# Two graph layers on one core: bank clears to ScalarE, a quarter of the value products to GpSimd, and a new order of layer 1

## What was changed

The clear of the three sum banks goes from TensorE (three matmuls with zeros) to ScalarE (one activation with scale 0 over the banks); only the first stage keeps the matmuls. The product of values and exponentials for tiles 12 to 15 of a stage goes from VectorE to GpSimd, which does it two stages of gathers later, between gather 11 and gather 12. The two picks of a start value become one VectorE operation with an accumulator each instead of a product and a reduction. Three selections use a tensor-tensor form with a broadcast operand in place of a tensor-scalar form. Class numbers are loaded into registers once in a stage. Three semaphores of weight loads become one. The loops of ScalarE, VectorE and TensorE have a new order.

```diff
             def attention(k):
+                if not 0 <= k < NC:
+                    return
...
+            def rows3(c):
+                if not 0 <= c < C:
+                    return
+                ge(pool, S["ag_done"], CT * c)
+                pool.wait_ge(S["ex_ready"], c + 1)
+                j = c % 2 * CT + 12
+                g.tensor_tensor(R[:, 3, :, :, 0:HD], KV[:, j:j + 4, D:2 * D].rearrange("p t (h d) -> p t h d", d=HD),
+                                EX[:, c % 2, 12:16, :].unsqueeze(3).to_broadcast([P, 4, H, HD]),
+                                ALU.mult).then_inc(S["r3_ready"], 1)
...
-                        if j % 4 == 0:
-                            ge(pool, S["r_ready"], G4 * (c - 2) + j // 4 + 1)
+                        if j % 4 == 0 and j < 12:
+                            ge(pool, S["r_ready"], 3 * (c - 2) + j // 4 + 1)
+                        if j == 12:
+                            ge(pool, S["r3_ready"], c - 1)
                         pool.indirect_dma_start(KV[:, par * CT + j, :], None, kv_tab,
...
-                        if j == 3 and 0 <= c - 4 < NC:
+                        if j == 3:
                             attention(c - 4)
+                        if j == 11:
+                            rows3(c - 2)
...
+            def zero_b(c):                                   # ScalarE
+                if not 1 <= c < C:
+                    return
+                act.wait_ge(S["ag_added"], 3 * c)
+                A_(SUMS_B[:, :, 0:AW], ones[:, 0:1].unsqueeze(2).to_broadcast([P, 3, AW]), ACT.Copy, scale=0.0
+                   ).then_inc(S["z_ready"], 1)
...
             def exps(c):
-                ge(act, S["r_ready"], G4 * (c - 1))
+                ge(act, S["r_ready"], 3 * (c - 1))
+                ge(act, S["r3_ready"], c - 1)
...
-                V.tensor_scalar(ends[:, 0, :], sel_t[:, :], F1s[:, P - 1:P], None, ALU.mult).then_inc(S["ends_ready"], 1)
+                V.tensor_tensor(ends[:, 0, :], sel_t[:, :], F1s[:, P - 1:P].to_broadcast([P, CT]), ALU.mult).then_inc(S["ends_ready"], 1)
...
             def pick_start(k, at_):
-                link(V.tensor_tensor(pick[:, k, :], bank(2)[:, at_:at_ + CT], sel_t[:, :], ALU.mult))
-                link(V.tensor_reduce(start[:, k:k + 1], pick[:, k, :], AX.X, ALU.add))
+                link(V.scalar_tensor_tensor(pick[:, k, :], bank(2)[:, at_:at_ + CT], 1.0, sel_t[:, :], ALU.mult, ALU.mult,
+                                            accum_out=start[:, k:k + 1]))
...
-            def zero_b(c):                                   # TensorE
-                ge(pe, S["ag_added"], 3 * c)
-                for r in range(3):
-                    mm(SUMS_B[:, r, 0:AW], zb[:, 0:P], zb[:, 0:AW], start=True, stop=True, skip_group_check=True)
...
             def sums(c, j):
-                    pe.wait_ge(S["r_ready"], G + 1)
+                    if k < 3:
+                        pe.wait_ge(S["r_ready"], 3 * c + k + 1)
+                    else:
+                        pe.wait_ge(S["r3_ready"], c + 1)
                     pe.wait_ge(S["rden_ready"], G + 1)
+                    if k == 0:
+                        ge(pe, S["z_ready"], c)
...
```

TensorE's loop after (before, sums of two stages were spread singly between the other steps, as the listing above shows):

```diff
             for c in range(-1, C + 5):
+                queries(c + 1, 0)
+                queries(c + 1, 1)
+                logits_across(c)
+                down(c - 4, 0)
+                attention_across(c - 3)
+                to_heads(c, 0)
+                sums(c - 1, 0)
+                sums(c - 1, 1)
+                sums(c - 1, 2)
+                output(c - 3)
+                to_tiles(c, 0)
+                sums(c - 1, 3)
+                down(c - 4, 1)
+                to_heads(c, 1)
+                queries(c + 1, 2)
+                queries(c + 1, 3)
+                to_tiles(c, 1)
+                sums(c - 1, 4)
...
+                sums(c - 1, 8)
+                max_by_edge(c)
+                queries(c + 1, 4)
+                norm_across(c - 3)
+                queries(c + 1, 5)
+                sums(c - 1, 9)
+                sums(c - 1, 10)
+                sums(c - 1, 11)
+                up(c - 3, 0)
+                sums(c - 1, 12)
...
+                sums(c - 1, 15)
+                queries(c + 1, 6)
+                queries(c + 1, 7)
+                carry(c)
+                up(c - 3, 1)
```

VectorE's loop after:

```diff
             for c in range(-1, C + 5):
+                logits(c, 0)
+                backward_carry(c - 1)
+                logits(c, 1)
+                products(c, 2)
+                minus_mean(c - 4)
+                stats2(c - 5)
+                backward(c - 1)
+                products(c, 3)
+                late_classes(c - 2)
+                norm2(c - 5)
+                carry_diff(c - 1)
+                rescale(c - 2)
+                minus_max(c - 1)
+                logits(c, 2)
+                products(c, 4)
+                logits(c, 3)
+                products(c, 5)
+                rows(c - 1, 0)
+                logits(c, 4)
+                carry_diag(c - 1)
+                logits(c, 5)
+                add_b(c - 2, 0)
+                products(c, 6)
+                add_b(c - 2, 1)
+                logits(c, 6)
+                add_b(c - 2, 2)
+                products(c, 7)
+                inverse_sums(c - 3)
+                logits(c, 7)
+                rows(c - 1, 1)
+                rows(c - 1, 2)
+                forward_ends(c)
+                forward_carry(c)
+                forward_starts(c)
+                products(c + 1, 0)
+                products(c + 1, 1)
+                residual(c - 3)
+                forward(c)
+                backward_ends(c)
+                stats1(c - 3)
```

More of the change, by code:

```diff
@@ L273, in gnn_two_layers @@
             loc_ready loc_st brk_ready brk_st lw_tr lw_ready head_tr rows8 masks_ready
-            w0_in wkv_in wq_in wso_in bias_in rows_in final_in cols_in  w_done wst_ready  m_ready  b1_ready
+            weights_in wso_in bias_in rows_in final_in cols_in  w_done wst_ready  m_ready  b1_ready
             rowp   acc_clear q_ux_clear
@@ L281, in gnn_two_layers @@
             cd_ready c_exp csel_ready cdiag_ready cs_done fac_ready df_ready ex_ready ab_ready a1_ready r_ready rden_ready
-             ag_done ag_added scaled
+             ag_done ag_added scaled r3_ready z_ready
              f_rd f_att f_ap f_at f_wo f_y  f_mv  f_rs f_nm f_n1 f_np f_nt f_up f_relu     f_2
@@ L324, in _ @@
             q(Xs[0:NREST, NFULL, :], a["x"][P * NFULL:N, :]).then_inc(x_in[NPIECE - 1], 16)
-            q(W0, w_view(a["L0_gnn_W"])).then_inc(S["w0_in"], 16)
+            q(W0, w_view(a["L0_gnn_W"])).then_inc(S["weights_in"], 16)
             sp.wait_ge(S["conv_a"], 1)
@@ L337, in _ @@
             q(WST, w_view(a["L1_gnn_Wskip"])).then_inc(S["wso_in"], 16)
-            q(WKV[:, :, 0:D], w_view(a["L1_gnn_Wk"])).then_inc(S["wkv_in"], 16)
-            q(WKV[:, :, D:2 * D], w_view(a["L1_gnn_Wv"])).then_inc(S["wkv_in"], 16)
+            q(WKV[:, :, 0:D], w_view(a["L1_gnn_Wk"])).then_inc(S["weights_in"], 16)
+            q(WKV[:, :, D:2 * D], w_view(a["L1_gnn_Wv"])).then_inc(S["weights_in"], 16)
             with nc.allow_non_contiguous_dma(reason="columns of at most 1024 numbers"):
@@ L366, in _ @@
             q(row_qm[:, D:2 * D], a["L1_gnn_bo"].partition_broadcast(P)).then_inc(S["bias_in"], 16)
-            q(WQM[:, :, 0:D], w_view(a["L1_gnn_Wq"])).then_inc(S["wq_in"], 16)
+            q(WQM[:, :, 0:D], w_view(a["L1_gnn_Wq"])).then_inc(S["weights_in"], 16)
             sp.wait_ge(S["tabs"], 1)
@@ L523, in _ @@
                                                 ).then_inc(landed[(par * CT + j) // 2], 16)
-                        if j == 3 and 0 <= c - 4 < NC:
+                        if j == 3:
                             attention(c - 4)
-                elif 0 <= c - 4 < NC:
+                        if j == 11:
+                            rows3(c - 2)
+                else:
                     attention(c - 4)
+                    rows3(c - 2)
         @block.scalar
@@ L707, in _ @@
             for c in range(-1, C + 5):
+                norm1(c - 4)
                 edge_to_node(c - 2, 3)
+                carry_exp(c - 1)
+                norm1_across(c - 4)
+                node_to_edge(c, 3)
                 exps(c - 1)
+                edge_to_node(c - 1, 0)
+                relus(c - 4, 0)
+                denominators(c - 1, 0)
                 node_to_edge(c + 1, 0)
-                carry_exp(c - 1)
-                denominators(c - 1, 0)
-                relus(c - 4, 0)
+                node_to_edge(c + 1, 1)
                 denominators(c - 1, 1)
-                edge_to_node(c - 1, 0)
+                factors(c - 1)
+                relus(c - 4, 1)
+                node_to_edge(c + 1, 2)
+                zero_b(c - 1)
+                attention_across(c - 3)
                 denominators(c - 1, 2)
-                node_to_edge(c + 1, 1)
-                factors(c - 1)
+                edge_to_node(c - 1, 1)
```

(120 more changed lines are left out.)

## What the kernel has to compute

```python
h = jnp.maximum(_layernorm(x), 0.0)
q, k, v = (h @ Wq + bq), (h @ Wk + bk), (h @ Wv + bv)        # 8 heads of 32
logits = jnp.sum(q[dst] * k[src], axis=-1) / np.sqrt(HD)
m = segment_max(logits, dst)
ex = jnp.exp(logits - m[dst])
denom = segment_sum(ex, dst)
out = segment_sum(v[src] * (ex / denom[dst])[..., None], dst) + (h @ Wskip + bskip)
x1 = _layer_norm(h + out @ Wo + bo, g1, be1)
x = x + _layer_norm(x1 + relu(x1 @ W1 + b1) @ W2 + b2, g2, be2)
```

## Baseline

| | before |
|---|---|
| median of 3 runs, us | 1362.87 |
| lowest, highest, us | 1359.02, 1363.84 |
| profiled execution, us | 1360.31 |
| its span, us | 1358.5 |
| TensorE busy | 1086.6 us (80%) |
| VectorE busy | 886.4 us (65%) |
| GpSimd busy | 856.5 us (63%) |
| ScalarE busy | 547.8 us (40%) |

### One profiled run, no edit

One profiled execution on the slowest core, in us unless ns is written; L12 is line 12 of the kernel. 1 busy time (PEld: TensorE's weight loads), 2 busy tenths in 40 slices (PEclk: granted clock), 3 DMA queues, 4 the chain that ended last, 5 costly groups with the idle time before them and its releaser, 6 DMA issues.

```text
span 1358.5 us, 22074 instructions
## 1 busy us (share of the span) xinstructions
PE 1086.6 (80%) x5442; PEld 794.8 (59%) x5442; DVE 886.4 (65%) x2353; ACT 547.8 (40%) x1500; POOL 856.5 (63%) x885
## 2 busy tenths in 40 slices
PE   1178778778867877833768999999999999999996
PEld 0156545545544554512445777777777777777875
DVE  7728444444444444323877898888889888888962
ACT  3101111111111111112455567667666766766652
POOL 2477777777777777617457565766676666576600
PEclk9779778778778788876788899999999999999999
DMA  8373444444444454429666677777777777777600
GB/s 257 104 209 111 147 152 140 147 154 138 144 151 146 137 153 150 130 77 289 189 205 198 192 224 218 225 224 218 224 223 222 224 223 220 213 224 221 184 17 20
DMA packets 104559, 239.20 MB, mean 176 GB/s; under 512 B 18159, under 2 KB 51291, under 8 KB 104442
## 3 DMA queue, kind: packets, MB, share of 16 engines
q0 software_dynamic: 53504, 164.28, 40.5%
q1 hardware_dynamic: 50938, 73.51, 17.3%
HBM read 212.81 MB, written 24.92 MB: 175 GB/s over the span
## 4 chain that ended last, share of the span: by engine, by line
POOL 27%; PE 26%; issue 18%; DMA 17%; DVE 9%; ACT 1%; SPq 1%; POOLq 1%; DVEq 0%; ACTq 0%
POOL gather_region L521 24%; PE ps L1343 12%; DMA gather_region<-h_tab,src_e 10%; PE ps L1371 4%; PE ps L1375 3%; DMA gather_region<-kv_tab,src_e 3%; POOL slot_region L506 2%; DMA final_region<-q_tab 2%; DVE wide_region L901 1%; POOL gather_region L497 1%; PE ps L1531 1%; PE ps L1590 1%; PE ps L1358 1%; DVE wide_region L1056 1%; DMA wide_region<-in_L_gnn_Wq 1%
## 5 line engine op out<-in xcount | busy, mean ns | idle before, releaser
L521 POOL DMA_INDIRECT gather_region<-kv_tab,src_e x416 | 416.3, 1001 | 269.1 <-DVE wide_region L1167 119.7
L497 POOL DMA_INDIRECT gather_region<-h_tab,src_e x416 | 399.1, 959 | 144.5 <-issue 90.2
L1343 PE MATMUL ps<-gather_region,wide_region 128*128 128x256 f32 x832 | 260.3, 463 | 100.7 <-DMA gather_region<-h_tab,src_e 96.6
L1343 PEld LDWEIGHTS ps<-gather_region,wide_region 128*128 128x128 f32 x832 | 182.7, 232 | 165.8 <-issue 138.0
L1531 PE MATMUL ps<-wide_region,slot_region 128*128 128x264 f32 x832 | 260.6, 413 | 4.4 <-issue 3.5
L1465 PE MATMUL ps<-final_region,slot_region 128*128 x1248 | 186.1, 285 | 62.1 <-DMA final_region<-q_tab 31.8
L1056 DVE TENSOR_TENSOR wide_region<-gather_region,ps 128x512 f32<-128x512 f32 x208 | 141.9, 682 | 88.4 <-DMA gather_region<-kv_tab,src_e 50.8
L1465 PEld LDWEIGHTS ps<-final_region,slot_region 128*128 128x128 bf16 x1248 | 123.2, 100 | 122.7 <-issue 82.6
L1531 PEld LDWEIGHTS ps<-wide_region,slot_region 128*128 128x128 f32 x832 | 136.2, 193 | 23.6 <-issue 9.8
L1063 DVE TENSOR_REDUCE logits<-wide_region 128x16 f32<-128x512 f32 x208 | 140.1, 674 | 0.2
L621 ACT ACTIVATE wide_region<-iota_j,loc_e 128x128 f32<-128x128 f32 x416 | 131.9, 393 | 0.1
(11 more groups left out here) (294 smaller groups left out, 1290.5 us busy)
## 6 DMA issues: line engine op xcount, KB each, us to landing
final_region<-q_tab SPq DMA_DIRECT2D x78, 187.5 KB
slot_region<-loc_lin SPq DMA_DIRECT2D x26, 512.0 KB, 6.6
gather_region<-h_tab,src_e POOLq DMA_INDIRECT x416, 3.7
gather_region<-kv_tab,src_e POOLq DMA_INDIRECT x416, 4.3
kv_tab<-slot_region SPq DMA_DIRECT2D x25, 250.0 KB
ux_tab<-slot_region SPq DMA_DIRECT2D x25, 250.0 KB
final_region<-ux_tab SPq DMA_DIRECT2D x25, 250.0 KB
q_tab<-slot_region SPq DMA_DIRECT2D x25, 187.5 KB
```

The source lines that it names most:

```text
L497: pool.indirect_dma_start(G0[:, par * CT + j, :], None, h0_tab, bass.IndirectOffsetOnAxis(src_e[:, t:t + 1], 0)).then_inc(landed[(par * CT ...
L521: pool.indirect_dma_start(KV[:, par * CT + j, :], None, kv_tab, bass.IndirectOffsetOnAxis(src_e[:, t:t + 1], 0)).then_inc(landed[(par * CT ...
L1343: mm(one(sums_a(par), r[t]), A0[:, par, j, :], G0[:, par * CT + j, :], start=False, stop=True, skip_group_check=True).then_inc(S["l0_mm"], 1)
```

## A guess before measuring

TensorE, 97% busy in layer 1's 26.0 us stages, was taken as the bound. About 25.1 us for TensorE and GpSimd, with some loss, gave 25.4 us: 0.6 us less in 26 stages, 16 us in all, so 1347 us (1326 to 1374).

## Measured

New time over old: 1.0238, so slower.

| | before | after |
|---|---|---|
| median, us | 1360.94 | 1394.51 |
| lowest, highest, us | 1358.19, 1363.84 | 1392.98, 1395.95 |
| span of the profiled execution, us | 1358.5 | 1391.2 |
| ratio to before, 95% interval | | 1.0238 (1.0199 to 1.0277) |

The kernel became slower by 33.6 us. All of it lies in layer 1: from the first to the last attention product of GpSimd, which marks the stages, the trace before has 614.3 us (718.0 to 1332.3) and the trace after 646.8 us (719.2 to 1366.0), 32.5 us more. In the steady part the 15 stages between 825.6 and 1217.4 us took 26.1 us each before; the 14 between 829.1 and 1217.0 us take 27.7 us each after.

The account below looks back on a forecast made before the run.

Parts of the forecast that it names:

- GpSimd needs 25.0 us of a stage, it just fits: GpSimd, layer 1 stage: gathers 20.3 us, attention product 1.4 us, new product 3.3 us; 25.0 us beside TensorE's 25.1 us.
- the same 1.40 us read as one wait for VectorE's multiplication: GpSimd's attention product, steady stages: 1.40 us against 0.63 us early in layer 1, the difference being one wait for VectorE.
- 1.4 us leave VectorE and products come earlier: VectorE, each stage: one multiplication and two reductions go, 1.4 us; earlier products take part of TensorE's 0.6 us wait.
- TensorE sets the pace, so 0.5 us less of it is 0.5 us less of a stage: TensorE, layer 1 stages: 97% busy; removing three clearing matmuls saves 0.5 us a stage on the busiest engine.
- The way to the other side: GpSimd, each stage: product 5.6 us under contention, 27.3 us needed, gathers late, kernel near 1395 us; slower by over 0.5%: 0.20.

## Review

### Why the prediction was wrong

It forecast 1347 us, 16 us less than before; measured were 1394.51 us, 33.6 us more (ratio 1.0238, 1.0199 to 1.0277).

**The main cause.** GpSimd's product of the last four tiles costs the time, not the new order and not the clear on ScalarE. With the product given back to VectorE and everything else of the change kept, the kernel took 1357.9 us, as fast as before (ratio 0.9984, 0.9961 to 1.0006); that is 36.6 us less than the whole change. How it costs: the product stands between the gathers of a stage, and in the new order those gathers are part of a chain that closes on itself once a stage. VectorE's second multiplication frees a buffer, GpSimd issues gathers 4 to 15, the last lands and is used some 7.6 us later, and 3.3 us after that GpSimd starts gather 4 of the next stage: 16.56 + 7.59 + 3.28 = 27.43 us in a stage of the trace after, the length of the stage; so it is in 12 of 14 steady stages. Without the product the same chain is 14.76 + 7.32 + 3.72 = 25.80 us. With the product moved in front of gather 4, where GpSimd waits for VectorE anyway, the kernel took 1373.7 us, so that 20.8 us of the 36.6 came back. The new order is not needed for a loss: in the old order, with the product on GpSimd as the only change of the work, the kernel took 1379.7 us, 19 us more than before; whether by later gathers or by VectorE operations that it held, that run doesn't tell.

**Step: GpSimd needs 25.0 us of a stage, it just fits. This step failed.** The sum was too high: the product was priced at 3.3 us (2.5 us, four times the attention product, and a wait of 0.8 us) and took 1.93 us, with 0.26 us of gap behind it. GpSimd needed some 22.7 us of a stage of 27.7 us and waited 5.0 us. But whether an engine's work fits into the stage is not the question when its waits stand in one place and the new work in another. After the change the waits were in front of gather 0, of the attention product and of gather 4, for VectorE; the work was put behind gather 11, where nothing was waited for. The prediction added up an engine's busy time and slack, and never asked which gathers are needed by whom before the next buffer is freed.

**Step: the same 1.40 us read as one wait for VectorE's multiplication.** Borne out as far as the traces go: before, the attention product of 1.40 us ended 0.47 us behind the multiplication that it ran beside; after the change it takes 0.62 us and is no longer beside one.

**Step: 1.4 us leave VectorE and products come earlier.** It failed: no account was made of what GpSimd's product does to VectorE. A VectorE scan with two SBUF inputs beside it went from 0.48 to 2.86 us in the steady stages, so VectorE's busy time in a stage went up from some 22.9 to 23.9 us. This is the most striking line of the trace and yet not the main cost here: with the product two gathers earlier the scan was at 0.48 us again and the kernel took 1397.0 us, no less than 1394.5. A hold can cost only where it is in the chain of waits: with the product in front of gather 4, it held the operation ahead of the reciprocal by 0.56 us in the mean, one of the reasons why that kernel was not as fast as the one with the product on VectorE. (The forecast's numbers here are also a little off: one multiplication of 1.21 us and two reductions of 0.17 us are 1.55 us, and VectorE was busy for 114.9 of 130 us, which is 3.0 us of slack in a stage and not 3.5 us.)

**Step: TensorE sets the pace, so 0.5 us less of it is 0.5 us less of a stage.** In the old order it set it, with 97% busy. With the product on VectorE and the clear on ScalarE, TensorE's busy time is 24.1 us of a stage, 1.3 us less than before, and the stage is 25.8 instead of 26.1 us. The clear accounts for 0.5 us of the 1.3 us; the rest came with the new order, which the prediction had put at nothing. Most of the gain turned into idle time of TensorE: in 7 of 15 stages of that kernel the profile's chain goes through the gathers, in the others through steps of TensorE and VectorE that wait for each other, and both kinds are nearly as long as the old stage.

**The way to the other side** named 1395 us, the measured time, and that was luck: it had the product at 5.6 us and GpSimd full, where the product took 1.93 us and GpSimd waited 5.0 us in each stage. Nearest to the runs was its point that gathers land late: the profile's chain goes through the last gather in 12 of 14 stages, and in a mean stage that gather starts 2.0 us further behind gather 4 than with the product on VectorE.

What stays open: how the last 15.8 us (1373.7 to 1357.9 us), with the product in GpSimd's slack, divide between the hold in the chain (0.56 us in the mean, where a steady stage is 0.9 us longer), a later landing of the last gather, and stages in which TensorE's granted clock fell to 0.94. Open too is why two fills of 1.3 us together, added on GpSimd to the kernel with the product on VectorE, cost the same 23 to 24 us between gather 11 and gather 12 and in front of the attention product, where GpSimd waits. In the second place the profile's chain went through the last gather in only one of 15 stages, and TensorE's granted clock was 0.94 in five of twelve.

### What to carry to other kernels

An engine with 4 us of slack in a stage can't take 2 us of work at any place: find in the trace where it waits, and try the work there. When the order is pipelined by hand and buffers are double, follow the chain of waits until it returns to the same instruction one stage later, and do it for several stages: its length is the stage, and a second chain can be nearly as long. Measure even so: work in the slack was not free in either run here that put it there. An operation that has grown to six times its length looks like the cause, but moving it out of the way for one run can show that it is not the main one.

### What the runs showed of the hardware

- While GpSimd multiplies two tensors in SBUF (128 x 1024, 1.93 us), some VectorE operations wait for its end: a scan of two SBUF tensors took 2.86 instead of 0.48 us, a 128 x 1 operation 1.16 instead of 0.15 us in the mean, and a TENSOR_SCALAR with one tensor input, in SBUF, 0.73 instead of 0.17 us in the mean. A reduction of 128 x 512 beside the product took 0.65 us and a multiplication of an SBUF tensor with one in PSUM 0.69 us, as elsewhere. The scan started 0.64 us before the product and still ended behind it.
- It works the other way too: beside VectorE's 1.2 us multiplication of two SBUF tensors a gather takes 1.72 instead of 0.95 us on GpSimd, and the 128 x 256 product 1.40 instead of 0.61 us.
- The product of 128 x 1024 took 1.93 us on GpSimd and 1.22 us on VectorE, 1.6 times. The Trainium skill, GPSIMD Engine Reference, section Key points, puts VectorE at about twice as fast for elementwise work; no run here reached two.
- A gather lands 3.9 us after its issue in the median of the trace after, but where the profile's chain goes through the last one of a stage, VectorE uses it 7.3 to 8.5 us after its issue. The DMA engines were busiest after its issue in the stage shown: 0.94 of 1016 to 1020 us, against 0.70 over the steady stretch. Two large loads (250 and 512 KB) had been issued at 1013.9 and 1014.3 us, in front of the last gather's 1015.0 us. That they delay it is not shown.
